# Products of field pairs: the first store without its hold, the GpSimd fill taken out

### Which function is being tuned?

```python
# inputs (512, 40, 64) f32, w (64, 64) f32
PAIR_I, PAIR_J = np.triu_indices(40, k=1)            # 780 pairs i < j
xw = jnp.einsum('bfd,de->bfe', inputs, w)
p = xw[:, PAIR_I, :] * inputs[:, PAIR_J, :]          # (512, 780, 64)
return p.reshape(512, -1)
```

### What does the change do?

The fill, its semaphore and both waits for it are removed. The first store then waits, like all others, only for `chunk_ready`.

```diff
@@
-PACE_FILL = 11500
-PACE_FROM = 400
@@
-        loads_paced = sem("loads_paced")
@@ sync_program
             sp.dma_start(x_sb[:, 2 * row:tiles * row], x_rows[:, 2 * row:tiles * row]).then_inc(x_rest_landed, DMA_DONE)
 
-
-            sp.wait_ge(loads_paced, 1)
             for c, pairs in enumerate(chunk_pairs):
                 sp.wait_ge(chunk_ready, c + 1)
@@ gpsimd_program
-
-
-            pool.wait_ge(x_first_early_landed, DMA_DONE)
-            nc.gpsimd.memset(products[:, PACE_FROM * dim:PACE_FROM * dim + PACE_FILL], 0.0).then_inc(loads_paced, 1)
@@ vector_program
-
-            first_filled = min(c for c in range(len(chunks)) if ring_start[c] + chunk_pairs[c] > PACE_FROM)
@@
             for c, chunk in enumerate(chunks):
-                if c == first_filled:
-                    dve.wait_ge(loads_paced, 1)
                 if displaced[c] is not None:
```

### What does the profiler show before the change?

The page is one execution under the profiler, slowest core; times in us unless marked ns, Lnnn a source line. Parts: engine busy times, 40 slices in busy tenths (PEclk is TensorE's granted clock), DMA queues, the critical chain, the costliest instruction groups (busy, mean ns, idle before and its releaser), DMA issues.

```text
span 254.2 us, 761 instructions
## 1 busy us (share of the span) xinstructions
PE 62.9 (25%) x250; PEld 33.5 (13%) x250; DVE 216.8 (85%) x126; ACT 40.4 (16%) x49; POOL 10.4 (4%) x7
## 2 busy tenths in 40 slices
PE   3567658620530260006458000300000000000000
PEld 2433323310310220003132000200000000000000
DVE  0899999999999999999999999999999999920000
ACT  3442462330330330003333002010000000000000
POOL 5900000000000000000000000000000000000000
PEclk9997875795596587555758755555555555555555
DMA  7999999999899999999999998999998999999993
GB/s 262 449 414 439 417 449 452 412 431 471 380 458 470 391 413 446 501 411 426 427 413 487 393 473 381 431 454 445 430 438 380 472 406 420 520 409 417 453 441 138
DMA packets 3394, 107.51 MB, mean 423 GB/s; under 512 B 449, under 2 KB 449, under 8 KB 577
## 3 DMA queue, kind: packets, MB, share of 16 engines
q1 hardware_dynamic: 3312, 107.48, 98.1%
q10 hardware_dynamic: 80, 0.02, 0.0%
HBM read 5.26 MB, written 102.24 MB: 423 GB/s over the span
## 4 chain that ended last, share of the span: by engine, by line
DVE 85%; DMA 2%; issue 1%; SPq 0%; DVEq 0%
DVE products L355 60%; DVE products L345 23%; DVE products L367 2%; DMA x_sb<-x_dram 2%; SPq L130 0%; DVEq L327 0%
## 5 line engine op out<-in xcount | busy, mean ns | idle before, releaser
L355 DVE TENSOR_TENSOR products<-xw_sb,x_sb 128x3328 f32<-128x3328 f32 (+32 forms) x60 | 153.7, 2601 | 0.0
L345 DVE TENSOR_TENSOR products<-xw_sb,x_sb 128x2240 f32<-128x2240 f32 (+21 forms) x36 | 60.4, 1726 | 7.1 <-DMA x_sb<-x_dram 7.1
L192 PE MATMUL xT_ps<-ident,x_stage 128*128 128x128 f32 x76 | 18.0, 412 | 64.6 <-ACT x_stage L272 64.6
L201 PE MATMUL xwT_ps<-xT_sb,w_twice 64*64 64x512 f32 x76 | 29.3, 909 | 0.0
L192 PEld LDWEIGHTS xT_ps<-ident,x_stage 128*128 128x128 f32 x76 | 14.1, 214 | 67.1 <-ACT x_stage L272 67.1
L294 ACT COPY xw_sb<-xw_ps 128x1024 f32<-128x1024 f32 (+1 forms) x10 | 9.7, 971 | 77.9 <-DVE products L345 77.1
L207 PE MATMUL xw_ps<-ident,xwT_sb 128*128 128x128 f32 x76 | 11.4, 296 | 29.2 <-ACT xwT_sb L285 29.2
L285 ACT COPY xwT_sb<-xwT_ps 128x1024 f32<-128x1024 f32 (+1 forms) x10 | 9.7, 970 | 44.6 <-PE xwT_ps L201 44.6
L207 PEld LDWEIGHTS xw_ps<-ident,xwT_sb 128*128 128x128 f32 x76 | 8.9, 150 | 41.9 <-ACT xwT_sb L285 41.9
L272 ACT COPY x_stage<-x_sb 128x1024 f32<-128x1024 f32 (+1 forms) x10 | 10.1, 1007 | 0.0
L279 ACT COPY xT_sb<-xT_ps 128x1024 f32<-128x1024 f32 (+1 forms) x10 | 9.8, 977 | 1.2 <-PE xT_ps L192 1.2
(11 more groups left out here) (11 smaller groups left out, 2.0 us busy)
## 6 DMA issues: line engine op xcount, KB each, us to landing
out_dram<-products SPq DMA_DIRECT2D x1, 7520.0 KB, 24.9
out_dram<-products SPq DMA_DIRECT2D x1, 7072.0 KB, 20.5
out_dram<-products SPq DMA_DIRECT2D x1, 6944.0 KB, 28.3
out_dram<-products SPq DMA_DIRECT2D x1, 6624.0 KB, 29.7
out_dram<-products SPq DMA_DIRECT2D x1, 6528.0 KB, 19.3
out_dram<-products SPq DMA_DIRECT2D x1, 6240.0 KB, 21.9
out_dram<-products SPq DMA_DIRECT2D x1, 6048.0 KB, 23.3
out_dram<-products SPq DMA_DIRECT2D x1, 5952.0 KB, 26.9
```

What stands on the lines that cost most here:

```text
L192: last = nc.tensor.transpose(xT_ps[:, k, :], x_stage[:, k * P:(k + 1) * P], ident[:, :])
L201: last = nc.tensor.matmul(xwT_ps[d_rows, k:k + BANK // P, :], w_twice[d_rows, :], xT_sb[d_rows, k:k + BANK // P, :], start=True, stop=True)
L345: return nc.vector.tensor_tensor(products[:, at:at + later * dim].rearrange("p (j e) -> p j e", e=dim), xw_sb[:, xw_at:xw_at + dim].unsque ...
L355: return nc.vector.tensor_tensor(products[:, at + dim:at + dim + PAIR * both * dim].rearrange("p (f j e) -> p f j e", f=PAIR, e=dim), xw_s ...
```

### How long did it take before?

| | before |
|---|---|
| median of 3 runs | 253.99 us (253.68 to 254.12) |
| the profiled execution | 255.5 us, its span 254.2 us |
| VectorE (DVE) busy | 216.8 us, 85% |
| ScalarE (ACT) busy | 40.4 us, 16% |
| TensorE (PE) busy | 62.9 us, 25% |
| GpSimd (POOL) busy | 10.4 us, 4% |
| DMA | 107.51 MB, mean 423 GB/s |
| mean granted TensorE clock | 0.626 of full speed |

### Did it help?

Change in run time: +0.27%.

| | before | after |
|---|---|---|
| median of 12 runs | 254.04 us (253.68 to 254.26) | 254.72 us (254.31 to 255.26) |
| ratio | | 1.0027, 95% interval 1.0020 to 1.0035 |
| the profiled execution, its span | 255.5 us, 254.2 us | 254.8 us, 253.2 us |
| first product / first store issued | 7.09 / 13.12 us | 6.34 / 11.73 us |

The account below looks back on a forecast made before the run. The prediction took the DMA queue to bound the kernel around the change: 0.6 us off a wait off its path, 0 us off the bytes and VectorE's gain hidden made 0.0 us, so 254.0 us, from 253.4 to 254.8 us.

Parts of the forecast that it names:

- The DMA queue bounds the kernel there and to the end: Around the change, 10 to 15 us: all 16 DMA engines taken (share 1.05), 444 GB/s; the queue does not run dry.
- VectorE's time is hidden: Whole span: VectorE is busy 85%; its lead of 29.8 us at the end hides what it gains without the fill.
- The store stands behind the load, so being in line sooner starts none of its bytes sooner and costs nothing: First store behind the last load, which lands at 16.8 us: 0.6 us sooner in line, 0 us off the bytes.
- The sum: Whole kernel: 0.6 us off a wait off the queue's path, 0 us off the bytes, VectorE's gain hidden; 0.0 us.
- 0.6 us of hold are removed: Before the first store: SyncE's 0.6 us wait for the fill's end goes, so issue moves from 13.12 to about 12.5 us.
- The wait's row: Profile row of SyncE's wait for the GpSimd fill's end before the first store, read as 0.6 us.
- the 12.5 us that the prediction reckoned with: Forecast issue time of the first store without the fill, about 12.5 us instead of 13.12 us.
- The strongest way to slower: Rest of the last load: store packets let in 0.6 us sooner mix with it, 254.8 us; slower by over 0.2%: 0.19.
- The fill might slow the loads: Loads landing in the memory the fill writes: its removal could speed them by some tenths; the rates show no loss.

### Why was the prediction right on the range and wrong on the likeliest case?

The prediction was 254.0 us, from 253.4 to 254.8 us, with the larger chance (0.66) for no change: it took the store for one that only stands in line earlier, and added nothing for that.

The main cause of the measured outcome (254.04 to 254.72 us, ratio 1.0027, interval 1.0020 to 1.0035): without its hold the first store is in the queue while the last load of x still has about 3 us to go, and each DMA engine's last load packets before the store (two on 13 of the 16) then take about 1.2 us instead of 0.76 us. That costs each engine 0.72 us (0.08 us before). The DMA engines stay taken from there on, so the end moves by as much: the median engine finishes its last packet at 251.3 us, and at 250.6 us in the kernel that holds the store without a fill. With the fill left in and only the wait for it removed the kernel took 254.75 us; without the fill but with the store held to 13.2 us by another event it took 254.01 us.

- *The DMA queue bounds the kernel there and to the end.* Right: the engines stay taken, both kernels move 434 GB/s from 20 to 240 us, and what is lost at 15 us is still lost at the end.
- *VectorE's time is hidden.* Right, and more: no slowing of VectorE by the fill can be seen, its first product took 2.76 us with and without it.
- *The store stands behind the load, so being in line sooner starts none of its bytes sooner and costs nothing.* The first half held: the store's first packet began at 15.11 us, when the first engine was through with its load packets (14.59 us before). The second half is the step that failed. It took the load's pace as fixed, whatever stands behind it. With the store in line the stretch from 10 to 15 us moved 381 GB/s for 444. The sum missed a term of +0.7 us.
- *0.6 us of hold are removed.* Too small: the first store came 1.4 us earlier. The wait's row was read from an execution in which two of the 16 DMA engines were late, so the second load landed about 0.7 us late, VectorE began at 7.09 us (6.3 to 6.8 us in all other kernels' traces) and had the chunk ready only 0.6 us ahead of the fill's end. In the execution with the fill kept and no hold, the chunk was stored at 11.79 us and the fill ended at 13.21 us. The difference matters, because without slow packets an engine that is not late turns to the store between 14.5 and 15.1 us: a store issued at 13.1 us or later has at most two slow packets ahead of it, both on late engines, one at 11.7 us has 29. No store was issued between, so the 12.5 us that the prediction reckoned with stays untested.
- *The strongest way to slower: the store's packets mix with the load's and make the queue less efficient, 254.8 us.* In its outcome this is what happened, at 254.72 us: the load's packets become slow with the store behind them. No packet of the store is recorded ahead of the last packet of an engine's load, so a mixing of packets is not shown. The 254.8 us had no sum behind it, and the measured time lies 0.08 us inside the range; that it came so near is luck. Its wording "for the rest of the load" was right for a store at 11.7 us by chance: a store at 9.1 us slows only the load from about 12.3 us on. The prediction had rows of the kernel before alone, and they could not price this, since there the store arrives when the load is almost done. Rows of a kernel that avoids a cost can't show its price.
- *The fill might slow the loads.* None is seen: the kernel without the fill and with a held store took 254.01 us, that of before 254.03 us in the same comparison.

The profile can't say what in a DMA engine is short at the turn. The Trainium skill (DMA: Bandwidth & Descriptors, section "Two DMAs through the same engine are not ordered") says that the descriptors of one queue of an engine start in order but are pipelined, and that the engine's read side and write side are separate queues. By that rule the store's reads may begin while the load is not finished, which fits a loss that comes only just ahead of the turn and only with a store; no run here separates the two sides, so this is argued, not shown. What the runs do give is the price: 0.6 to 1.3 us for each engine.

### What carries over to other kernels?

On a queue that is full to the end, a store issued well before a load is done buys nothing and can slow the load's last packets: hold it until a microsecond or two before the load is done, by an event that occurs then anyway (here 1.3 to 1.9 us ahead cost nothing and about 3 us ahead cost 0.7 us; nothing between was tried). A wait that seems to lie off the critical path may be doing this; before it is removed, see what would then be in line behind what, and compare GB/s at equal DMA share on both sides of the turn. A profiled execution can lie off the median of its kernel because one DMA engine is late: before two spans are compared, see whether both executions are at their medians. And read a hold's length from more than one execution where it is the difference of two events that move on their own.

### What did the runs show of the hardware?

- The turn from loads to stores costs 0.6 to 1.3 us on each engine when the store is already in line: load packets of 20,480 bytes take up to 1,916 ns for 761. It falls on each engine's last two or three such packets, also when the store has been in line since 9.15 us. The packets of the first store itself keep their 733 ns.
- The loss is not tied to the issue of the store (issue at 9.15 us, slow from 12.3 us) nor to a number of packets (with packets of 4,096 bytes at the load's end 70 of 128 are slow, and 0.59 us are lost).
- A load issued at 11.80 us behind a load costs nothing (0 slow packets), nor does cutting one store in two (ratio 1.0001).
- The slowest of the 16 DMA engines sets when a transfer lands and when the kernel ends, and it can be far behind the rest: two engines 1.6 us late at the end of the last load, one 2.7 us behind the median engine at the end (253.6 for 250.9 us), in the execution of before that took 255.5 us.
- The fill of 11,500 elements per partition by GpSimd beside VectorE's products and the loads shows no cost for either (2.76 us for the first product with and without it; 254.01 us without it, 254.03 us with it).
